# hs, B and C chunks multiplied raw with the weights stationary; seven raw slots and four buffers of high parts

**Trace summary.** One profiled execution on the slowest core, in us unless ns is written; L12 is line 12 of the kernel. 1 busy time (PEld: TensorE's weight loads), 2 busy tenths in 40 slices (PEclk: granted clock), 3 DMA queues, 4 the chain that ended last, 5 costly groups with the idle time before them and its releaser, 6 DMA issues.

```text
span 315.3 us, 4824 instructions; the slowest of 8 cores (295.4 to 315.3 us)
## 1 busy us (share of the span) xinstructions
PE 302.4 (96%) x1742; PEld 212.2 (67%) x1742; DVE 232.1 (74%) x436; ACT 191.8 (61%) x310; POOL 67.3 (21%) x65
## 2 busy tenths in 40 slices
PE   7899997899999999999999999999999999989995
PEld 7445644766586877666768686566866769878874
DVE  4687866875989595968697765859968765588761
ACT  6458679759866654878455566757362765744310
POOL 4801102322070202320232230223225110000001
PEclk9999999888888888888888888889999999999999
DMA  5996998983598684633867475296961549440000
GB/s 121 322 347 189 306 324 303 352 341 135 188 323 286 229 310 162 236 137 131 290 245 266 153 249 185 95 323 243 336 211 51 174 182 305 170 166 2 0 2 33
DMA packets 11743, 66.41 MB, mean 211 GB/s; under 512 B 1928, under 2 KB 2824, under 8 KB 4936
## 3 DMA queue, kind: packets, MB, share of 16 engines
q1 hardware_dynamic: 11432, 66.11, 61.0%
q10 hardware_dynamic: 288, 0.00, 0.0%
HBM read 65.58 MB, written 0.52 MB: 210 GB/s over the span
## 4 chain that ended last, share of the span: by engine, by line
PE 85%; DVE 4%; ACT 3%; DMA 3%; issue 3%; SPq 0%; DVEq 0%; ACTq 0%
PE project L943 31%; PE out_sum L943 20%; PE transposed L916 10%; PE project L949 10%; PE mixed L1020 6%; DMA ring<-w_in_dram 3%; PE decay_logs L1008 2%; PE decay_logs L1149 2%; PE project L1176 1%; ACT high L464 1%; DVE conv L762 1%; DVE low L308 1%; PE out_sum L949 1%; ACT decay L533 1%; ACT conv L507 0%
## 5 line engine op out<-in xcount | busy, mean ns | idle before, releaser
L308 DVE TENSOR_TENSOR low<-ring,high 128x2048 fp32r<-128x2048 f32 (+1 forms) x36 | 76.9, 2155 | 7.0 <-ACT high L464 3.7
L943 PE MATMUL out_sum<-ring,gm 128*128 128x512 f32 x128 | 65.5, 660 | 0.0
L464 ACT ACTIVATE high<-ring 128x2048 fp32r<-128x2048 f32 (+1 forms) x31 | 56.5, 1826 | 2.0 <-DMA ring<-wq_dram 1.2
L943 PE MATMUL project<-high,xh 128*128 128x512 f32 (+1 forms) x128 | 55.0, 430 | 0.7 <-ACT xh L464 0.7
L762 DVE SCALAR_TENSOR_TENSOR conv<-transposed,cw,conv 128x127 f32<-128x127 f32 (+2 forms) x192 | 50.5, 339 | 3.2 <-ACT conv L507 3.2
L943 PE MATMUL project<-low,xh 128*128 128x512 f32 (+1 forms) x128 | 52.5, 410 | 0.0
L431 POOL TENSOR_TENSOR xch<-hsT,dtT 128x512 f32<-128x512 f32 x16 | 19.0, 1188 | 153.0 <-ACT hsT L464 153.0
L943 PEld LDWEIGHTS out_sum<-ring,gm 128*128 128x128 f32 x128 | 26.0, 210 | 27.4 <-issue 26.8
L943 PE MATMUL project<-ring,xT 128*128 128x512 f32 x88 | 42.3, 623 | 1.4 <-DMA ring<-w_in_dram 1.4
L784 DVE TENSOR_TENSOR gm<-transposed,nw 128x512 f32<-128x512 f32 x16 | 11.1, 691 | 38.3 <-PE transposed L916 38.3
L949 PE MATMUL project<-high,xl 128*128 128x512 f32 (+1 forms) x128 | 36.3, 410 | 0.0
(11 more groups left out here) (158 smaller groups left out, 407.9 us busy)
## 6 DMA issues: line engine op xcount, KB each, us to landing
ring<-w_in_dram SPq DMA_DIRECT2D x36, 1024.0 KB, 9.3
ring<-w_out_dram SPq DMA_DIRECT2D x16, 1024.0 KB, 7.0
ring<-wq_dram SPq DMA_DIRECT2D x4, 768.0 KB, 5.6
ring<-wo_dram SPq DMA_DIRECT2D x4, 768.0 KB, 9.4
ring<-w_ffn_dram SPq DMA_DIRECT2D x1, 1024.0 KB, 6.1
ring<-wk_dram SPq DMA_DIRECT2D x1, 768.0 KB, 5.7
ring<-wv_dram SPq DMA_DIRECT2D x1, 768.0 KB, 6.0
ring<-lora_dram SPq DMA_DIRECT2D x1, 512.0 KB, 9.3
```

Source lines behind the costliest of these rows:

```text
L308: subtract(lo, raw, hi.bitcast(F32), ALU.subtract).then_inc(s_low, 1)
L464: nc.scalar.activation(dst, src, ACT.Copy, **kw).then_inc(done, 1)
L943: ins = mm(dst, x, w, start=start and k == 0, stop=stop and not lows and k == len(terms) - 1)
```

**Timings so far.**

| what | value |
|---|---|
| time, median of 3 | 319.04 us (318.75 to 319.14) |
| the profiled execution: time, span of the slowest core | 317.12 us, 315.3 us |
| spans of the 8 cores | 315.3, 314.9, 295.6, 297.1, 297.0, 299.3, 297.5, 295.4 us |
| mean granted clock of the 8 cores | 0.905, 0.903, 1.000, 1.000, 0.993, 0.994, 0.998, 1.000 |
| TensorE busy | 302.4 us (96%) |
| VectorE busy | 232.1 us (74%) |
| ScalarE busy | 191.8 us (61%) |
| chain that ended last, TensorE's share | 85% |
| moved by DMA | 66.41 MB, mean 211 GB/s |

**Reference program.**

```python
x = x + _L0_attn_ref(_layernorm(x), in_proj_w, conv_w, conv_b, ...)   # the mixer
...
proj = jnp.einsum('bsd,ed->bse', x, in_proj_w)         # 128 x 512 times 512 x 18560
gate = proj[..., :INTER]                               # INTER = 8192
hBC = proj[..., INTER:INTER + CONV_DIM]                # hs (8192), B (1024), C (1024)
dt = proj[..., INTER + CONV_DIM:]
xc = conv1d_causal_4_taps(transpose(hBC)) + conv_b     # each channel by itself, along the tokens
hBC = jax.nn.silu(transpose(xc))
...
Y = per head: sum over s of (C B^T * L)[l, s] * (hs * dt)[s] + hs * D
g = Y * silu(gate)
out = g * rsqrt(mean of g*g in each of 8 groups) * norm_w
return out @ out_proj_w.T
...
x = x + _L0_xattn_ref(_layernorm(x), ctx_4096, Wq, Wk, Wv, Wo)
x = x + _L0_ffn_ref(_layernorm(x), lora_A, lora_B, W, bias, lora_weights)
```

**Modification.** The hs, B and C chunks leave the list of split chunks: all of them are now multiplied raw in float32. In their product the operands change places. The weights, 128x128 pieces, are the stationary operand, and the transposed x (128 tokens) is the moving one, so that the result has channels on the partitions; the copy to `pre` and the transposes of it go away, and the convolution reads the product's bank directly. hs from 3 on uses the bank PJ[0], gate only PJ[1]. The ring has 7 raw slots in place of 6, and 4 buffers of high parts in place of 5. The next hs product waits for the convolution of the previous one, as it writes the bank that this one reads. B 1 and C 1 are multiplied at the end of their turn.

```diff
-RING, HIGHS, LOWS = 6, 5, 3
+RING, HIGHS, LOWS = 7, 4, 3
...
-SPLIT = {"hs": "act", "gate": "act", "B": "act", "C": "act", "wk": "act", "wv": "act", "wq": "act", "wo": "vector", "ffn": "vector"}
-SPLITS = [c for c in CHUNKS if c[0] in SPLIT and c not in START + [("gate", 0), ("hs", 1), ("hs", 2), ("gate", 1)] + [("hs", 3)] + [("hs", t + 3) for t in range(2, NB - 3, BURST)]]
...
+SPLIT = {"gate": "act", "wk": "act", "wv": "act", "wq": "act", "wo": "vector", "ffn": "vector"}
+SPLITS = [c for c in CHUNKS if c[0] in SPLIT and c not in [("gate", 0), ("gate", 1)]]
...
-            return T0 if kind == "hs" else (Y if kind == "B" else OUT) if i == 0 else T1
+            if kind == "hs":
+                return {1: T0, 2: T1}.get(i, PJ[0])
+            return (Y if kind == "B" else OUT) if i == 0 else T1
...
-            def rows(kind, i):
-                n, u = order(kind, i), unit(kind, i)
-                act.wait_ge(s_used, done(kind, i))
-                if u >= 2:
-                    act.wait_ge(s_preT, u - 1)
-                copy(pre[:, u % 2], PJ[n % 2][:, :], s_pj)
             def first_tap(kind, i):
                 u, tile = unit(kind, i), unit_tile(kind, i)
-                act.wait_ge(s_preT, u + 1)
+                act.wait_ge(s_used, done(kind, i))
...
-            def project(kind, i, between=None):
-                n = order(kind, i)
-                if n >= 2:
-                    pe.wait_ge(s_pj, n - 1)
-                product(PJ[n % 2][:, :], xT, xh, xl, (kind, i), CH, s_used, between=between)
-            def rows_transposed(kind, i):
-                u = unit(kind, i)
-                pe.wait_ge(s_pj, order(kind, i) + 1)
-                if kind == "hs":
-                    if i:
-                        pe.wait_ge(s_conv, 12 * unit("hs", i - 1) + 12)
-                    else:
-                        pe.wait_ge(s_xl, 1)
-                if kind == "hs" and i >= 3:
-                    pe.wait_ge(s_gm, i - 2)
-                if kind == "B" and i == 0:
+            def gate_product(t, between=None):
+                if t:
+                    pe.wait_ge(s_pj, t)
+                product(PJ[1][:, :], xT, xh, xl, ("gate", t), CH, s_used, between=between)
+            def conv_product(kind, i, between=None):
+                if (kind, i) == ("B", 0):
                     pe.wait_ge(s_z, 1)
-                if kind != "hs" and i:
+                elif kind != "hs" and i:
                     pe.wait_ge(s_hsTe, next(t for t in range(NB) if (kind, i) in extra(t)) + 2)
-                transposes(unit_bank(kind, i), pieces(pre[:, u % 2], CPT, 128), s_preT)
+                elif (kind, i) == ("hs", 1):
+                    pe.wait_ge(s_xl, 1)
+                elif (kind, i) == ("hs", 2):
+                    pe.wait_ge(s_hsTe, 1)
+                elif kind == "hs" and i:
+                    pe.wait_ge(s_conv, convolved("hs", i - 1 if i > 3 else 0))
+                w, dst = loaded(kind, i), unit_bank(kind, i)
+                for c in range(CPT):
+                    for k in range(KT):
+                        cols = slice(k * CH + c * 128, k * CH + (c + 1) * 128)
+                        ins = mm(dst[:, c * S:(c + 1) * S], w[:, cols], xT[:, k, :], start=k == 0, stop=k == KT - 1)
+                    if between is not None and c == CPT // 2 - 1:
+                        between()
+                ins.then_inc(s_used, 1)
...
                 pe.wait_ge(s_g, t + 1)
-                pe.wait_ge(s_conv, 12 * unit("hs", min(t + 2, NB - 1)) + 12)
-                if t == NB - 1:
+                if t:
                     pe.wait_ge(s_gm, t)
+                else:
+                    pe.wait_ge(s_conv, convolved("hs", 1))
                 transposes(T0, pieces(g, CPT, 128), s_gT)
...
                 if t and t + 2 < NB:
-                    project("hs", t + 2, second_turn if t == 1 else None)
+                    conv_product("hs", t + 2, second_turn if t == 1 else None)
                 for b in late[1:2]:
                     decay_logs(b)
                 mixed(t)
-                if t + 2 < NB:
-                    rows_transposed("hs", t + 2)
                 if t == 0:
                     decay_logs(2)
-                    project("gate", 1, lambda: decay_logs(3))
+                    gate_product(1, lambda: decay_logs(3))
                 if t == CB_AT:
                     multiply_bc(1)
                 for b in late[2:3]:
                     decay_logs(b)
-                for kind, i in extra(t):
-                    project(kind, i)
                 if t:
                     out_product(t - 1)
                 for b in late[3:]:
                     decay_logs(b)
                 if t and t + 1 < NB:
                     hs_transposed(t + 1)
-                    project("gate", t + 1)
+                    gate_product(t + 1)
                 for kind, i in extra(t):
-                    rows_transposed(kind, i)
+                    conv_product(kind, i)
```

More of the change, by code:

```diff
@@ L49, in schedule @@
 def schedule():
-    project, units, chunks, uses = [], [], [], []
+    units, chunks, uses = [], [], []
     def add(kind, i, unit):
-        project.append((kind, i))
         chunks.append((kind, i))
@@ L66, in schedule @@
             add("hs", t + 2, True)
-        for kind, i in extra(t):
-            add(kind, i, True)
         if t >= 1:
@@ L74, in schedule @@
             chunks.append(("out", t - 1))
+        for kind, i in extra(t):
+            add(kind, i, True)
     wq, wo = [("wq", kv) for kv in range(XKV)], [("wo", kv) for kv in range(XKV)]
@@ L77, in schedule @@
     uses += [("out", NB - 1), ("wk", 0)] + wq[:3] + [("wv", 0), wq[3]] + wo + [("lora", 0), ("ffn", 0)]
-    return project, units, chunks, uses
+    return units, chunks, uses
 def extra(t):
@@ L87 @@
 START = [("hs", 0), ("B", 0), ("C", 0)]
-PROJECT, UNITS, CHUNKS, USES = schedule()
-SPLIT = {"hs": "act", "gate": "act", "B": "act", "C": "act", "wk": "act", "wv": "act", "wq": "act", "wo": "vector", "ffn": "vector"}
-SPLITS = [c for c in CHUNKS if c[0] in SPLIT and c not in START + [("gate", 0), ("hs", 1), ("hs", 2), ("gate", 1)] + [("hs", 3)] + [("hs", t + 3) for t in range(2, NB - 3, BURST)]]
+UNITS, CHUNKS, USES = schedule()
+SPLIT = {"gate": "act", "wk": "act", "wv": "act", "wq": "act", "wo": "vector", "ffn": "vector"}
+SPLITS = [c for c in CHUNKS if c[0] in SPLIT and c not in [("gate", 0), ("gate", 1)]]
 def high_done(kind, i):
@@ L185, in decoder_layer @@
             decay = sb1("decay", [128, DECAYS, HB, S])
-            pre = sb1("pre", [128, 2, CH])
             conv = sb1("conv", [128, 2, CPT, S])
@@ L245, in decoder_layer @@
         s_cum, s_seg = sem("cum_stored"), sem("seg_loaded")
-        s_pj = sem("projection_read")
-        s_preT, s_tap, s_conv, s_silu = sem("rows_transposed"), sem("first_tap"), sem("tap_added"), sem("conv_silu")
+        s_pj = sem("gate_read")
+        s_tap, s_conv, s_silu = sem("first_tap"), sem("tap_added"), sem("conv_silu")
         s_cb, s_cbm = sem("cb_product"), sem("cb_masked")
@@ L264, in unit @@
             return UNITS.index((kind, i))
-        def order(kind, i):
-            return PROJECT.index((kind, i))
         def done(kind, i):
@@ L320, in unit_bank, with convolved @@
         def unit_bank(kind, i):
-            return T0 if kind == "hs" else (Y if kind == "B" else OUT) if i == 0 else T1
+            if kind == "hs":
+                return {1: T0, 2: T1}.get(i, PJ[0])
+            return (Y if kind == "B" else OUT) if i == 0 else T1
         def q_bank(kv):
             return PJ[0 if kv == 1 else 1]
+        def convolved(kind, i):
+            return 12 * unit(kind, i) + 12
         def cb_bank(n):
@@ L349, in _ @@
             sp.dma_start(cb[:, :], conv_b).then_inc(s_par, 16)
-            for n in range(2, RING - 1):
+            for n in range(2, 5):
                 chunk(n)
@@ L355, in _ @@
             sp.dma_start(cum_h, cum_p[:, :, :].bitcast(F32)).then_inc(s_cum, 16)
-            chunk(RING - 1)
+            chunk(5)
             sp.wait_ge(s_cum, 32)
@@ L365, in _ @@
                 sp.dma_start(tile[:, :], value).then_inc(s_skip, 16)
-            for n in range(RING, len(CHUNKS)):
+            for n in range(6, len(CHUNKS)):
                 chunk(n)
@@ L516, in gate @@
             def gate(t):
-                n = order("gate", t)
                 act.wait_ge(s_used, done("gate", t))
@@ L520, in gate @@
                     act.wait_ge(s_g, t)
-                nc.scalar.activation(sg[:, :], PJ[n % 2][:, :], ACT.Silu).then_inc(s_pj, 1)
+                nc.scalar.activation(sg[:, :], PJ[1][:, :], ACT.Silu).then_inc(s_pj, 1)
             def hs_rows(t):
@@ L544, in kq_ready @@
                 copy(dst, src[0:XD, :].rearrange("p (h s) -> p h s", s=S), s_kqTe)
-            rows("hs", 0)
             act.wait_ge(s_par, 32)
             first_tap("hs", 0)
-            rows("B", 0)
             first_tap("B", 0)
@@ L552, in _ @@
```

(39 more changed lines are left out.)

**Effect.** The edit saved 7.4% of the run time.

| what | before | after |
|---|---|---|
| time, median | 319.09 us (318.75 to 321.61, 4 runs) | 295.87 us (295.44 to 296.37, 4 runs) |
| ratio, 95% interval | | 0.9257 (0.9207 to 0.9307) |
| spans of the cores in the profiled execution | 315.3 us (core 0) to 295.4 us (core 7) | 292.1 to 293.7 us |
| mean granted clock of the cores | 0.905 and 0.903 (cores 0, 1), 0.993 to 1.000 (the others) | 0.998 to 1.000 |
| the same pair, compared again later | 300.87 us (299.27 to 301.47, 8 runs) | 296.49 us, ratio 0.9839 (0.9809 to 0.9870) |

In the first comparison every execution of the kernel before ran at least as long as the profiled one, which had two cores at a reduced clock, and none of the changed kernel did.

A forecast was written before the change was run, and what follows sets the result against it. TensorE was taken as the bound in the middle of the mixer, busy 40 of 40 us at clock 0.81. From 319.0 us, -1 (TensorE work), -1 (idle time) and +0.5 (end) gave about 317.5 us, range 311 to 323.

The forecast's parts named there:

- the sum: Whole kernel: 319.0 us, less 1 on TensorE, less 1 of its idle time, plus 0.5 at the end, about 317.5 us.
- the base: Whole kernel: the starting time of 319.0 us, with TensorE work priced at a granted clock of 0.81.
- the clock may move either way: Whole kernel: the granted clock may move either way with the mix of products, which widens the range; no separate size.
- TensorE's own work: Middle of the mixer: eleven chunks cost about +4.5 us, nine save about 5.5 us, leaving -1 us on TensorE.
- The eleven chunks from split to raw: hs, B 1 and C 1 products: each pays 4.24 - 3.15 - 0.68 = +0.41 us, +4.5 us together.
- The nine chunks that were raw already: Raw chunks lose only the transposes, 0.68 us at 0.81 and an estimated 0.55 at full clock: about -5.5 us.
- The idle time of 3 us between 40 and 80 us: TensorE between 40 and 80 us: relief of VectorE and ScalarE and earlier convolution inputs give back 1 us of 3 idle.
- The end, +0.5 us: End of the kernel: one buffer of high parts less delays wq 2 and wo 0, costing +0.5 us.
- The strongest rival: Start: weights arrive no sooner, raw chunks save nothing, +4.5 meets -2, 321.5 us; slower by over 0.2% had 0.30.
- The new form's price: hs, B, C products: 32 instructions at the B by C product's rate, 1.06 us for 8, so 4.24 us.

**Why the prediction was wrong.**

The forecast was 317.5 us, a range of 311 to 323, for a measured 295.87 us. Its direction was right and its size was not. The main cause of the measured 23 us is the granted clock in the executions of the kernel before, and not work that the change took away. In its profiled execution cores 0 and 1 stood at 0.81 from 55 to 214 us and took 315.3 and 314.9 us, while cores 2 and 7 ran the same program at 1.0 in 295.6 and 295.4 us. The changed kernel's cores took 292.1 to 293.7 us, all at 0.998 or more. With both kernels compared again on one chip, in executions where no core fell below 0.987, the difference was 4.4 us (300.87 to 296.49 us, ratio 0.9839, 0.9809 to 0.9870). The first comparison gives nearly the same by itself: the median span of the six cores of before that were not at 0.81 was 297.1 us, that of the changed kernel's eight 293.1 us. The other 18 to 19 us are the clock. So the change by itself gave 4.4 us where the sum had 1.5.

**The step that failed** is the base: "The sum is 319.0 - 1 - 1 + 0.5". It took 319.0 us, and the prices at 0.81, for the kernel's own, to be kept by the changed one. The spans of the eight cores already said otherwise: six of them took 295.4 to 299.3 us. With that read, the forecast had two cases. The slowest of the six took 299.3 us, and the time was 1.8 us over the span (317.12 against 315.3 us), so the base was 301.1 us, and by the same sum 299.6 us would have come out if every core keeps its clock, and 317.5 us if one doesn't. The kernel before took 300.87 us when it was measured again. The sentence that the clock may move either way was there, but the range of 311 to 323 didn't hold the first case.

**Whether the change keeps the clock up** is not shown. For it speaks that all four executions of before in the first comparison took 318.75 us or more and none of after's more than 296.37. Against it: the changed kernel too took 317.92 us in one execution, with cores 4 and 5 at 0.905 and 0.904; and the kernel before ran eight times on that same chip at 300.9 us with no core under 0.987. With 51.6 us of ScalarE and VectorE work put back into the changed kernel, all cores stayed at 0.993 or more, but with the kernel before at its full clock on that chip too, this decides nothing. On another chip, where before took 305.7 us, all four variants that were run had stretches at 0.81, some before the first split product. Odds of such an event would need many executions; they stay open.

On TensorE's clock the Trainium skill ("TensorE: Matmul & The Clock Gate", Part 1: The HAM clock gate) describes a peak-current limit that takes the whole die to 13/16, 81.2% of 2.4 GHz. The level agrees with the rows here, 0.81, between the two levels of 1.2 and 2.4 GHz. That the whole die falls does not: in the kernel before cores 2 and 3 stayed at 1.000 beside the pair 0 and 1 of their own die, which had 0.905 and 0.903 in the mean, and in the execution of the changed kernel that took 317.92 us cores 6 and 7 stayed at 1.000 beside the pair 4 and 5. The measurement decides.

**TensorE's own work**, predicted as -1 us, did not change: at clock 1.0 it was busy for 279.99 us before and 280.08 us after (core 7 of both). The eleven chunks from split to raw were priced at +0.41 us each, taken at 0.81. At full clock a turn with such an hs chunk went from 11.60 to 11.97 us, +0.37 us. The nine chunks that were raw already were priced at -5.5 us, as if they lost the transposes (0.59 us at full clock) and nothing else. But their new product takes 0.13 us more, and the out product, now right behind the heads' `mixed`, takes 3.63 us in place of 3.44 us. A turn with a raw chunk took 12.21 us in the old orientation and takes 11.97 us in the new one, so -0.24 us each.

**The idle time of 3 us between 40 and 80 us**, of which 1 us was counted, is where the gain at full clock lies. TensorE's idle time in the whole span of core 7 fell from 15.4 to 12.9 us, as much as the span itself (295.4 to 293.0 us). Three waits are gone between 40 and 80 us: 1.06 us for ScalarE's copy to `pre`, 1.29 us for the convolution ahead of the transposes of g, and 0.53 us for `pre` again. Block 0's weighting of g began at 44.0 us in both, block 1's 3.0 us earlier (58.27 to 55.25 us), and of the 3.4 us by which block 15's began earlier (230.13 to 226.73 us) only 0.4 were gained after that: 2.5 us of idle time went there, and 2.1 us of TensorE work came in. Part of the gain is the relief of VectorE and ScalarE: put back in full it cost 1.8 us of the 4.4.

**The end, +0.5 us** for the one buffer of high parts less: the lead of 3.4 us at the last block had shrunk to 2.4 us at the end of the span (295.4 against 293.0 us), so +1.0. The mechanism was the predicted one: the rounding of wo 0 came later, and its 0.95 us now stand on VectorE ahead of a copy that TensorE waits for in the cross-attention, 1.46 us in place of 0.46. This is read from the trace; no run moved that rounding alone.

**The strongest rival**, that the raw chunks at the start save nothing because weights arrive no sooner, came true in part. From the first product to the transposes of g in block 0, a stretch with five and a half of the raw chunks in it, the median core took 34.0 us before (the six not at 0.81) and 32.6 us after, so 1.4 us less, where the transposes less the longer product make 2.5 us. In core 7 even this was lost to a first product that began 1.4 us later (9.83 and 11.20 us; over the cores it began at 9.7 to 12.1 us in the kernel before). Later the weights did come sooner: DMA moved 341 GB/s between 40 and 80 us in core 7 against 279 before, and TensorE was busy for 39.4 of 40 us against 36.5.

**The new form's price** from the B by C product, 4.24 us at 0.81 and so 3.45 us at full clock, held nearly: 3.57 us measured. What it left out is the 0.19 us that the product behind it lost.

**What to carry to other kernels.**

Before pricing a change from the slowest core's rows, look at the span and the granted clock of every core: where two of eight run at 0.81 and end 20 us after the rest, that need not be the kernel's own, and the base of the sum is the slowest of the cores at full clock, with the other case as a second one. A comparison in which one side never shows the reduced clock has to be repeated, on another chip if possible, before its ratio is taken for the change's worth. And where a float32 product's result is transposed afterwards, making the weights the stationary operand paid here: 0.24 us per turn on TensorE (12.21 to 11.97 us), and the waits for the copy between, together 7 us of 299.5. Price such a change by a whole turn and not by its rows one by one: 0.59 us of transposes less, 0.13 us of product more and 0.19 us that the next product lost. Against three fp32r products the raw form costs TensorE time (11.60 to 11.97 us a turn); what paid for it was the time in which TensorE no longer waited.

**What the runs showed of the hardware that was not expected.**

The reduced clock came in two shapes. One was a long stretch of two neighbouring cores: 159 us at 0.81, with the others of the same die at 1.0. The other, on the chip where the kernel before took 305.7 us, was short stretches, the first beginning between 16 and 20 us. They too went by neighbouring pairs. In one execution of the kernel with raw products in the old orientation cores 4 and 5 were at 0.81 from 18 to 32 us and back at 1.00 from 36 us, while cores 6 and 7 stood at 1.00 until 32 us and at 0.81 from 36 to 48 us.

Three fp32r products lose less at a lower clock than float32 ones. A chunk of 12 fp32r matmuls of 512 columns took 2.81 us at 1.0 and 3.15 us at 0.81, a factor of 1.12; a raw float32 chunk 3.43 and 4.21 us, a factor of 1.23, that of the clock (1 / 0.81 = 1.23). So something beside the clock sets part of the fp32r matmul's pace at full clock, 0.234 us each; what, no run here tells.
